# Expert first layer partly applied to an earlier GRU state, with a 16-bit product of the difference at the end, and gating in seven steps

**Profile.** How to read it: one execution, slowest core, us unless ns; L and a number is a source line. 1 busy time by engine, 2 the same in 40 slices (tenths; PEclk the granted TensorE clock), 3 DMA queues, 4 the chain that set the end, 5 groups by cost and what they waited for, 6 DMA issues and landing times.

```text
span 138.4 us, 3657 instructions; the slowest of 8 cores (137.3 to 138.4 us)
## 1 busy us (share of the span) xinstructions
PE 117.1 (85%) x1128; PEld 88.0 (64%) x1128; DVE 123.6 (89%) x509; ACT 109.0 (79%) x449; POOL 10.3 (7%) x37
## 2 busy tenths in 40 slices
PE   5568999897787879999959888988888888999990
PEld 2257999696343446896926444866766766767980
DVE  1989899999999999994699999999999999998761
ACT  4366899988889887754799999989999998785640
POOL 7600000000000000002580000000000000000000
PEclk9996899999999999999995999999999999999998
DMA  4463960000000000000000000000000000000001
GB/s 115 135 217 91 346 189 2 5 0 5 2 0 0 0 5 2 0 5 0 2 0 0 0 7 0 0 2 5 2 0 0 0 5 2 0 2 0 5 2 31
DMA packets 2472, 4.10 MB, mean 30 GB/s; under 512 B 136, under 2 KB 1552, under 8 KB 2448
## 3 DMA queue, kind: packets, MB, share of 16 engines
q1 hardware_dynamic: 2304, 3.74, 8.9%
q10 hardware_dynamic: 144, 0.08, 0.2%
HBM read 3.76 MB, written 0.07 MB: 28 GB/s over the span
## 4 chain that ended last, share of the span: by engine, by line
PE 41%; DVE 32%; issue 12%; ACT 11%; POOL 2%; DVEq 1%; POOLq 0%
PE ps L959 40%; DVE g_new L788 8%; DVE l_d L603 4%; DVE g_d L808 3%; DVE l_ig L596 3%; DVE g_rough L798 3%; DVE g_rh L779 2%; ACT g_rz L508 2%; ACT g_rz L506 2%; DVE l_h L591 2%; ACT g_cand L498 2%; ACT g_keep L509 2%; DVE l_c L616 1%; ACT l_ifo L461 1%; DVE pick_gate L566 1%
## 5 line engine op out<-in xcount | busy, mean ns | idle before, releaser
L461 ACT ACTIVATE l_ifo<-ps 128x384 f32<-128x384 f32 (+1 forms) x52 | 25.0, 482 | 0.0
L454 ACT ACTIVATE l_g<-ps 128x128 f32<-128x128 f32 (+1 forms) x52 | 14.4, 278 | 9.3 <-PE ps L959 6.6
L506 ACT ACTIVATE g_rz<-ps 128x128 f32<-128x128 f32 (+1 forms) x64 | 18.0, 282 | 4.0 <-PE ps L959 1.7
L616 DVE TENSOR_TENSOR_SCAN l_c<-l_ifo,l_c,l_ig 128x128 f32<-128x128 f32 (+1 forms) x39 | 18.6, 476 | 0.7
L498 ACT ACTIVATE g_cand<-ps 128x128 f32<-128x128 f32 (+1 forms) x64 | 18.5, 289 | 0.4 <-PE ps L959 0.2
L959 PE MATMUL ps<-warm_rhs 128*128 128x384 bf16 (+1 forms) x67 | 17.5, 365 | 1.5 <-POOL warm_rhs L378 1.5
L509 ACT ACTIVATE g_keep<-ps 128x128 f32<-128x128 f32 (+1 forms) x64 | 18.3, 286 | 0.0
L508 ACT ACTIVATE g_rz<-ps 128x128 f32<-128x128 f32 (+1 forms) x64 | 17.8, 278 | 0.2 <-PE ps L959 0.2
L459 ACT ACTIVATE l_tc<-l_c 128x128 f32<-128x128 f32 (+1 forms) x52 | 15.8, 304 | 0.6 <-DVE l_c L616 0.6
L788 DVE TENSOR_TENSOR g_new<-g_rz,g_cand 128x128 f32<-128x128 f32 (+1 forms) x64 | 15.9, 248 | 0.4 <-ACT g_cand L498 0.4
L959 PE MATMUL ps<-g_d,gu_parts 128*128 128x128 bf16 x64 | 11.4, 224 | 3.8 <-DVE g_d L808 0.6
(11 more groups left out here) (182 smaller groups left out, 289.8 us busy)
## 6 DMA issues: line engine op xcount, KB each, us to landing
w<-in_W SPq DMA_DIRECT2D x1, 1024.0 KB
rest<-in_rest SPq DMA_DIRECT2D x1, 768.0 KB, 4.6
wx_x<-in_wx_x SPq DMA_DIRECT2D x1, 320.0 KB, 3.3
wh<-in_Wh SPq DMA_DIRECT2D x1, 256.0 KB, 2.7
wx_x<-in_wx_x SPq DMA_DIRECT2D x1, 192.0 KB, 3.4
small<-in_small ACTq DMA_DIRECT2D x1, 79.5 KB, 3.5
out<-sums SPq DMA_DIRECT2D x1, 64.0 KB, 2.6
w<-in_W SPq DMA_DIRECT2D x1, 0.5 KB
```

What stands on the lines that cost most here:

```text
L454: act.activation(cell[:, j, :], l_pre(j, 3), ACT.Tanh).then_inc(l_g_ready, 1)
L461: act.activation(ifo[:, j, :, :].rearrange("p g t -> p (g t)"), l_pre(j, 0, 3), ACT.Sigmoid).then_inc(l_ifo_ready, 1)
L506: act.activation(rz[:, j, 0, :], g_pre(j, 0), ACT.Sigmoid).then_inc(g_r_ready, 1)
L616: dve.tensor_tensor_scan(l_c[:, j * CH:(j + 1) * CH], ifo[:, j, 1, :], ig[:, j, :], l_c[:, j * CH - 1:j * CH] if j else 0.0, ALU.mult, ALU ...
```

**Old kernel.**

- time, median of 3: 140.13 us (139.99 to 140.18)
- profiled execution: own time / span: 140.2 us / 138.4 us
- span of the eight cores: 137.3 to 138.4 us
- busy: PE / VectorE / ScalarE / GpSimd: 117.1 / 123.6 / 109.0 / 10.3 us
- chain that ended last: PE 41%, VectorE 32%, issue 12%, ScalarE 11%
- granted TensorE clock, mean of a core: 0.972 to 0.988

**Task.**

```python
x = x + attention(lstm(x, cond))             # (2, 512, 128), band of 32, layer norm
h = gru(cond, x)                             # h = (1-z) h + z tanh(W x + U (r h) + ...)
g = softmax(h @ gate); keep the 2 largest, divide by their sum
hid = relu(einsum('btd,edh->beth', h, W1) + b1)      # 8 experts, 128 -> 256
out = x + einsum('bte,betd->btd', g, einsum('beth,ehd->betd', hid, W2) + b2)
```

**Change tried.** The products of the first expert layer are divided into W1 times a base state (taken by GpSimd after sweep 9, counted from 0) and W1 in bf16 times the bf16 difference between the final state and that base. 12 of the 16 bias products are issued in steps 8 to 19 of the GRU, 12 base products in steps 45 to 56, each behind a wait for the sigmoid of r of its step; the other four of each kind stand after the last step, where 12 matmuls on unused data stood. The 16 bf16 copies of W1 are made on ScalarE in steps 32 to 47. The logits are taken from all four chunks with masked gate weights. Gating has 7 operations instead of 13, ReLU 6 instead of 16, three copies move from VectorE to ScalarE, and the last state change is computed inside the gating. The biases are no longer given to the ReLU. The guard factor 2^-8 scales the difference and so enters the settled flag. The core of the diff:

```diff
+BASE_SWEEP = 9
+GUARD = 2.0 ** -8
...
+        UNIT_AT = [(5, 0), (5, 1)] + [(bank, at) for bank in range(4) for at in (1, 2, 3)] + [(4, 0), (4, 1)]
+        UNIT_GROUPS = [(0, 2), (2, 5), (5, 8), (8, 11), (11, 14), (14, 16)]
+        def units_pre(lo, hi):
+            bank, at = UNIT_AT[lo]
+            return ps[:, bank, at * CH:(at + hi - lo) * CH]
+        ROWS_AT = [6, 7, 0, 1, 2, 3, 5, 4]
+        GROUPS_FOR_ROWS = [1, 2, 3, 3, 4, 5, 5, 6]
         def expert_rows(e):
...
+            return ps[:, ROWS_AT[e], 0:D]
+        logits, most_row = ps[:, 4, 3 * D:3 * D + NE], ps[0:1, 6, D:2 * D]
+        gates_bias, gates_T_pre, x2_rows = ps[:, 5, D:2 * D], ps[0:NE, 5, 2 * D:3 * D], ps[:, 5, 3 * D:4 * D]
...
+            pool.tensor_scalar(own_guard[:, :], own, GUARD, None, ALU.mult)
+            for q in range(QUARTERS):
+                pool.tensor_scalar(own_gate_w[:, q, :], gate_w, own[:, q:q + 1], None, ALU.mult)
+            pool.drain().then_inc(own_consts, 1)
...
+            def base_state(states=0):
+                for q in range(QUARTERS):
+                    wait(pool, g_h_ready, states and states - (QUARTERS - 1 - q))
+                    quarter = g_h[:, 1 + q * CH:1 + (q + 1) * CH]
+                    if q == 0:
+                        pool.tensor_scalar(h_base[:, :], quarter, own[:, 0:1], None, ALU.mult).then_inc(base_step, 1)
+                    else:
+                        pool.tensor_scalar(h_quarter[:, :], quarter, own[:, q:q + 1], None, ALU.mult).then_inc(base_step, 1)
+                        pool.wait_ge(base_step, 2 * q)
+                        pool.tensor_tensor(h_base[:, :], h_base[:, :], h_quarter[:, :], ALU.add).then_inc(base_step, 1)
+                        pool.wait_ge(base_step, 2 * q + 1)
+            def first_own_change():
+                pool.tensor_scalar(base_guard[:, :], h_base[:, :], GUARD, None, ALU.mult).then_inc(base_step, 1)
+                pool.wait_ge(base_step, BASE_STEPS + 1)
+                pool.wait_ge(own_step, 1)
+                pool.tensor_tensor(own_sum[:, :], own_part[:, :], base_guard[:, :], ALU.subtract).then_inc(own_step, 1)
             inv_deviation()
             own_x2()
+            base_state((BASE_SWEEP + 1) * NCH)
+            first_own_change()
...
                     if ends and s == n:
                         act.wait_ge(g_h_ready, n - NCH + 1)
-                        act.activation(h_own[:, :], g_h[:, 1:CH + 1], ACT.Copy, scale=own[:, 0:1]).then_inc(h_own_step, 1)
+                        act.activation(own_part[:, :], g_h[:, 1:CH + 1], ACT.Copy, scale=own_guard[:, 0:1]).then_inc(own_step, 1)
...
+                    if s in beside:
+                        beside[s]()
             def experts():
...
+                def units(group):
+                    lo, hi = UNIT_GROUPS[group]
+                    act.wait_ge(hid_pre, group + 1)
+                    act.activation(hidden[:, lo:hi, :].rearrange("p u t -> p (u t)"), units_pre(lo, hi),
+                                   ACT.Relu).then_inc(hid_ready, 1)
                 act.activation(warm[:, 1:2], warm[:, 0:1], ACT.Exp)
...
+                units(0)
+                units(1)
                 act.wait_ge(gate_step, 2)
...
+                act.activation(exps[:, :], shifted[:, :], ACT.Exp).then_inc(exps_ready, 1)
+                units(2)
+                units(3)
+                units(4)
+                act.wait_ge(x2_rows_pre, 1)
+                act.activation(sums[:, :], x2_rows, ACT.Copy).then_inc(sums_begun, 1)
+                act.wait_ge(gT_pre, 1)
+                act.activation(gates_T[:, :], gates_T_pre, ACT.Copy).then_inc(gT_ready, 1)
+                units(5)
+                act.wait_ge(bias_pre, 1)
+                act.activation(sums_odd[:, :], gates_bias, ACT.Copy).then_inc(sums_begun, 1)
+            def w1_rounded(i):
+                def step():
+                    if i == 0:
+                        act.wait_ge(ffn_in, 16 * 3)
+                    act.activation(w1_guard[:, i, :], w1[:, i, :], ACT.Copy, scale=1.0 / GUARD).then_inc(w1_cast, 1)
+                return step
+            CASTS = {(GRU_ROUGH + 1) * NCH + i: w1_rounded(i) for i in range(NE * KH)}
...
-            def own_h(q):
+            def own_part_of(q):
                 quarter = g_h[:, 1 + q * CH:1 + (q + 1) * CH]
...
+                dve.wait_ge(own_step, q + 1)
+                total = own_change if q == NCH - 1 else own_sum[:, :]
+                dve.scalar_tensor_tensor(out=total, in0=quarter, scalar=own_guard[:, q:q + 1], in1=own_sum[:, :],
+                                         op0=ALU.mult, op1=ALU.add).then_inc(own_step, 1)
...
+                    if rough and k == BASE_SWEEP + 1:
+                        dve.wait_ge(base_step, max(1, 2 * j))
...
-                        own_h(1)
+                        dve.wait_ge(own_consts, 1)
+                        own_part_of(1)
                 if ends:
...
-                        own_h(q)
...
-                    own_h(NCH - 1)
+                    for q in range(2, NCH):
+                        dve.wait_ge(g_h_ready, n - (NCH - 1 - q))
+                        own_part_of(q)
                     state_change(n - 2)
-                    state_change(n - 1)
...
             def token_gates(beside=()):
...
+                dve.wait_ge(logits_ready, 1)
+                dve.max(largest[:, :], logits).then_inc(gate_step, 1)
+                dve.wait_ge(gate_step, 1)
+                dve.tensor_scalar(shifted[:, :], logits, largest[:, 0:1], None, ALU.subtract).then_inc(gate_step, 1)
+                dve.tensor_scalar(top[:, 0:2], largest[:, 0:2], largest[:, 0:1], None, ALU.subtract).then_inc(gate_step, 1)
+                dve.wait_ge(gate_step, 3)
+                dve.match_replace(struck[:, :], top[:, :], shifted[:, :], STRUCK).then_inc(gate_step, 1)
+                for step_beside in beside[0:1]:
+                    step_beside()
+                dve.wait_ge(gate_step, 4)
+                dve.wait_ge(exps_ready, 1)
+                dve.scalar_tensor_tensor(out=chosen[:, :], in0=struck[:, :], scalar=BELOW_LOGITS, in1=exps[:, :],
+                                         op0=ALU.is_lt, op1=ALU.mult, accum_out=row_sum[:, :]).then_inc(gate_step, 1)
+                dve.wait_ge(gate_step, 5)
+                dve.reciprocal(row_inv[:, :], row_sum[:, :]).then_inc(gate_step, 1)
+                dve.wait_ge(gate_step, 6)
+                dve.tensor_scalar(gates[:, :], chosen[:, :], row_inv[:, 0:1], None, ALU.mult).then_inc(gate_step, 1)
+                for step_beside in beside[1:]:
+                    step_beside()
+                dve.wait_ge(gate_step, GATE_STEPS)
             def add(e, total):
+                dve.wait_ge(out_pre, e + 1)
                 dve.scalar_tensor_tensor(out=total, in0=expert_rows(e), scalar=gates[:, e:e + 1], in1=total,
                                          op0=ALU.mult, op1=ALU.add).then_inc(sums_ready, 1)
             def first_shares(beside=()):
...
+                dve.wait_ge(sums_begun, 1)
+                add(0, sums[:, :])
+                dve.wait_ge(sums_ready, 1)
+                add(2, sums[:, :])
+                for step in beside:
                     step()
...
-                dve.tensor_copy(sums[:, :], x2_rows).then_inc(sums_ready, 1)
...
-                dve.tensor_scalar(sums_odd[:, :], expert_rows(1), gates[:, 1:2], None, ALU.mult).then_inc(sums_ready, 1)
-                dve.wait_ge(sums_ready, 1)
...
+                dve.wait_ge(sums_begun, 2)
+                add(1, sums_odd[:, :])
+            def last_shares():
                 dve.wait_ge(sums_ready, 3)
...
                 add(3, sums_odd[:, :])
+                add(4, sums[:, :])
                 dve.wait_ge(sums_ready, 4)
...
+                add(5, sums_odd[:, :])
                 dve.wait_ge(sums_ready, 5)
...
-                dve.wait_ge(sums_ready, 6)
                 add(6, sums[:, :])
                 dve.wait_ge(sums_ready, 7)
-                dve.tensor_tensor(sums_odd[:, :], gates_bias, sums_odd[:, :], ALU.add).then_inc(sums_ready, 1)
-                dve.wait_ge(sums_ready, 9)
                 dve.tensor_tensor(sums[:, :], sums[:, :], sums_odd[:, :], ALU.add).then_inc(sums_ready, 1)
...
-                dve.wait_ge(sums_ready, 10)
+                dve.wait_ge(sums_ready, 8)
                 add(NE - 1, sums[:, :])
...
+            def last_change():
+                at = slice(T - CH + 1, T + 1)
+                dve.wait_ge(g_h_ready, GRU_SWEEPS * NCH)
+                dve.wait_ge(g_guess_ready, (GRU_SWEEPS - GRU_ROUGH) * NCH)
+                dve.tensor_tensor(g_d[(GRU_SWEEPS - 1) % 2][:, at], g_h[:, at], g_guess(NCH - 1),
+                                  ALU.subtract).then_inc(g_d_ready, 1)
...
+            def units_bias(u, start=False):
+                mm(units_pre(u, u + 1), unit_rows, ident[:, BROWS + u:BROWS + u + 1].broadcast_to([128, CH]), start)
+            def units_base(u):
```

(174 more changed lines are left out.)

41 lines of the change are left out of this document (9 added, 32 removed).

**Effect.** Change in run time: +3.1%.

The changed kernel takes 144.33 us (median of 4, 144.10 to 144.86) against 140.07 us: a ratio of 1.0306, interval 1.029 to 1.0322. It is slower by about 4.3 us, outside the range of 138.2 to 141.2 us.

A forecast was written before the change was run, and what follows sets the result against it. Three stretches were to decide: the tail, the rough sweeps (ScalarE and matmul pipeline) and the exact sweeps (VectorE paces). 140.13 - 2.3 + 2.1 + 0.1 = 140.0 us, leaned down to 139.8; range 138.2 to 141.2.

The forecast's parts named there:

- The tail gives 2.3 us: Behind the last GRU state: last add starts near 132.8 where it stood at 135.04, about 2.3 us won.
- The rough sweeps lose 2.1 us: Rough GRU sweeps: waiting for the sigmoid, then a 0.22 us bias product, makes 0.86 us a step; 2.1 us lost over 12.
- Four chunks in flight may hide some of it: Rough sweeps: the loss may be partly hidden by four chunks in flight, so the forecast leaned from 140.0 to 139.8 us.
- The exact sweeps cost 0.1 us: Exact GRU sweeps: a 0.22 us product fits TensorE's 0.32 us idle; casts and GpSimd operations cost perhaps 0.1 us in all.
- The strongest way to a slower kernel: Exact steps: casts and fp32 products push 28 by 0.1 us each, rough loss in full; about 142 us; slower 0.33.

**Why the prediction was wrong.**

The prediction was 139.8 us, a little faster; it became 144.33 us. The main cause is that 12 fp32 bias products were put in the rough GRU sweeps, each behind a wait for the sigmoid of its own step. With them moved to exact sweeps and nothing else changed the kernel took 139.16 us, 5.2 less. The step of the prediction that failed is the cost of these rough sweeps: it was put at 2.1 us, at the high clock only, and the trace has 5.6.

- **The tail gives 2.3 us: right.** The last six operations on the sums were laid out to begin 7.0 us behind the last scan, and the last add to start 8.4 us behind it. The trace has 6.9 and 8.43 us. The last add stood at 10.66 before, so 2.2 us are won. The output's landing gave another 0.4.
- **The rough sweeps lose 2.1 us: this step failed. The line of waits was right, its size was not.** The prediction added 0.32 us to the sigmoid, 0.28 for it, 0.04 and a product of 0.22 to 0.86 us a step, against 0.64 before. That is 0.22 more a step and 2.6 us in twelve; it wrote 0.18 and 2.1, and with 2.6 its own sum would have been 140.5 us, slower than before. Two things were missing beyond that slip. First, behind a wait the fp32 weight load isn't hidden: from the load's start to the next chunk's first matmul it is 0.33 us, not 0.22, so a step takes 0.97 us at the high clock. As a step before took 0.69 to 0.73 us on the mean and not 0.64, this comes to 2.8 us over the stretch, close to the 2.6. Second, and larger, the clock: the sum was done at the high level only, though the kernel before already had 3.4 us at the low one in the same steps. There a step takes 1.37 us. With the wait for the own sigmoid taken away and the products kept, it still took 1.17 us at the low clock, with TensorE busy without a pause, and 0.69 to 0.70 at the high one. So at the low clock the products' own time is most of the cost, and at the high clock all of it is the wait in front of them. The slower stretch also stayed low for longer, 10.2 us on the slowest core instead of 3.4. The clock cost another 2.8 us in the trace. With matmuls of zeros that kept the clock high the kernel took 141.97 us.
- **Four chunks in flight may hide some of it: wrong.** TensorE takes its instructions for all four chunks in one order, and the wait stands among them. The step at the high clock is exactly the line 0.31 + 0.28 + 0.05 + 0.33 = 0.97 us, so nothing was hidden. With the products in another bank and a wait only for the sigmoid of the step before it was 140.84 us, and with the clock kept high too 138.84 us.
- **The exact sweeps cost 0.1 us: wrong for GpSimd, right for the rest.** Steps with a base product or a cast remain at 0.98 us. But the base state's operations on GpSimd slow VectorE's product from 0.26 to 0.47 us while they add, and VectorE sets these steps: 0.9 us where the base state is formed and, beside one more GpSimd subtraction, 0.3 us ahead of the last scan. The same seven operations done again, unread, cost 0.8 us more in the trace.
- **The strongest way to a slower kernel** was priced at about 142 us: casts and products pushing 28 exact steps by 0.1 us each (they touch 25, as three have both). Those did no harm. That this way also ended slower is no credit to it: the time went beyond it by the rough sweeps and their clock, which was in no term.

**What to carry to other kernels.**

Work put in an engine's idle time is free only if it can start before the thing the engine idles for: behind a wait for the step's own result, its weight load and its length join the chain. Here 0.22 us of product took a step from 0.69 to 0.97 us at the high clock, and cost nothing (0.70) behind a wait that was long met. If a stretch of the kernel before runs at the lower granted clock, price every addition there at that level, since idle time of TensorE that is there at the high clock may be gone (1.17 us a step without the wait). Look at all cores, as the slowest sets the time. And before "GpSimd is idle" is taken for free, look what VectorE does beside it.

**What the runs showed of the hardware.**

The granted clock fell on all eight cores at the start of the GRU in the kernel before, behind TensorE being busy about half of the time, and 2 x 4 matmuls of zeros in that stretch of the changed kernel kept it up on all eight. With the bias products moved to another bank, and no such matmuls, it fell on four of the eight only. How long it stayed low differed between cores with the same program (3.4, 6.8 and 10.2 us in one execution of the changed kernel); what makes the difference wasn't settled. The low clock alone cost little where TensorE wasn't in line: with the products in the exact sweeps a core with 6.8 us of it took 8.93 us for 12 rough steps, and cores with 3.4 us took 8.76 to 8.79. Beside GpSimd's addition of 128x128 fp32, VectorE's product of two SBUF tiles went from 0.26 to 0.47 us. Beside GpSimd's product with a scalar, one such product took 0.34 instead of 0.28 us, and the subtraction with a PSUM operand stayed at 0.28.
